# Score groups of 384, 512 and 384 columns, and turned weights split ahead of the clip of q features, in the linear-attention stage

## The chip, the cores and the metric

The kernel runs on one core of a Trainium2 chip. Its engines are called TensorE (PE in the profile, with its weight loads as PEld), VectorE (DVE), ScalarE (ACT), GpSimd (POOL) and SyncE (SP); each has its own queue of instructions, and they wait for one another on semaphores. The metric is the device time of one execution in microseconds; less is better.

## The reference

The program is one layer of the macaron kind on a tensor `x` of 4 sequences by 512 tokens by 256 features: half a feed-forward block, an attention, half a feed-forward block. A feed-forward block is itself an RMS-normed causal softmax attention with 16 heads of 128, followed by a mixture of 16 experts of which 6 are taken per token. The change lies in the attention between them, whose core is:

```
q, k, v = proj(Wq), proj(Wk), proj(Wv)              # per head: 512 tokens x 128
attn  = softmax(q k^T / sqrt(128)) in blocks of 64 tokens;   local = attn v
phi(z) = clip(elu(z * phi_scale + phi_bias) + 1, 0, 10)
S += phi(k)^T v ;  Z += sum phi(k)                   # block after block
glob  = phi(q) S / max(phi(q) Z, 1e-6)
x = x + (local + glob) @ Wo + bo
```

The scan over `S` and `Z` is computed as full rows of scores: `phi(q) phi(k)^T`, masked block-causally, divided by the row sum, to which the softmax of the local blocks is added; the sum is turned (transposed) and multiplied by `v`. All large products are made of three: each fp32 operand is split into a high part rounded to fp32r and a low rest, and hi*hi, hi*lo and lo*hi are added.

## The kernel before

There are eight phases between barriers: norm, softmax attention and experts of the first feed-forward block (tiles `f1...`), norm and linear attention (`an...`, `aa...`), and the second feed-forward block (`f2...`). `attention_phase` serves both kinds of attention; with `linear=True` it is the `aa` stage, from about 1265 to 2090 us.

The stage runs 4 groups of 4 heads. A group has 16 head steps (4 sequences by 4 heads). The loop body is written out for steps n = 2 to 17 and looped over three groups; the last group is written out again. Step n holds work of three heads at once: features of head n+1, scores of head n, and turning and the product with v of head n-1. Every engine has its own `step` function, whose order is the order of its queue:

- TensorE: project q and k of head n+1; scores of head n in three units; turn head n-1 (ten transposes); local scores of head n; project one tile of v; weights times v of head n-1. Steps 5, 9, 13 and 17 add the output projection, 48 products.
- The units of scores are `S_UNITS`, lists of row tiles; row tile i of a sequence has 128*(i+1) columns. `[[3], [2], [1, 0]]` is 512, 384, 256+128 columns. They lie in two PSUM banks, `LINEAR_BANK = [0, 1, 0]`: unit 2 goes where unit 0 was, and waits for VectorE to have read unit 0 (`a_read`, in `scores`). The local scores take bank 1 after unit 1 has been read.
- ScalarE: copy q and k out of PSUM; exp and relu of both (`feature_parts`, L817 and L818); the high part of the turned weights (`turned_hi`, L847); the high part of the q features (`q_features_hi`, L822); the high part of v (L802); four local exponentials (L839); the high part of the output (L854).
- VectorE: mask and row sums of the three units (`linear_weights`, L989); the reciprocal of the row sums (`invert_linear`, L1005); sum of the q features (`features` with j = 0, L955) and their clip at 10 (L960); the low part of the turned weights (`turned_lo`, L1015, three instructions); the local row maximum (`local_max`, L980); the low part of v (L926); sum, clip and low part of the k features (L955, L962, L964); the reciprocal of the local sums (`invert_local`, L1009); in the next step the low part of the output (L1021).
- GpSimd: multiply the four row tiles by the reciprocal (`normalise`, L556); the low part of the q features (`q_features_lo`, L583); multiply the local weights by theirs (L566) and add them to the diagonal tiles (L572) (`add_local`), which frees the turn of the next step (`normed`); in some steps the low part of the next group's weights (L548).

The semaphores which the argument needs: TensorE's turn waits for `normed`, its product with v for `t_split` (the low part of the turned weights), its first unit of scores for `phi_q_done` (GpSimd) and `phi_k_done` (VectorE, the low part of the k features). `q_features_hi` waits for the clip of q through `phi_step`.

Of the kernel before, what the change touches and what calls it, by code (L numbers as in the profile page):

```python
# [15 lines left out]
F32 = mybir.dt.float32  # L16
# [312 lines left out]
SPLIT_STEP = {12: "v", 13: "qk0", 14: "qk1", 15: "qk2", 16: "qk3", 2: "o"}  # L329
PROJ_BANKS, S_BANKS, T_BANKS = 2, 2, 3  # L330

S_UNITS = [[3], [2], [1, 0]]
SU = len(S_UNITS)

LINEAR_BANK, LOCAL_BANK = [0, 1, 0], 1

# [67 lines left out]
def attention_phase(nc, tag, linear, hT_hi, hT_lo, acc, weights, consts, side=None):  # L404
# [5 lines left out]


    ident, ident_bf, causal_bf, local_bf, block_mask, bo = consts
    (wqk_hi, wqk_lo, wv_hi, wv_lo, wo_hi, wo_lo, phi_sc), (w_loads, phi_load, w_views) = weights
    with ExitStack() as ctx:
        new_sem = ctx.enter_context(phase_semaphores(nc))
# [366 lines left out]
        def _(act):  # L782
# [73 lines left out]
            def step(g, n, last=False):  # L856
                scored = not last or n < STEPS
                projects = not last or n + 1 < STEPS
                if SPLIT_STEP.get(n) != "v":
                    split_piece(weights_hi, g, n, last)  # L860
                if scored and not linear:
                    exponents(g, n, 0)
                if projects:
                    qk_part(g, 0, n + 1)
                    if linear:
                        qk_part(g, 1, n + 1)
                        feature_parts(g, 0, n + 1)
                        feature_parts(g, 1, n + 1)
                if scored and not linear:
                    for unit in range(1, SU):  # L870
                        exponents(g, n, unit)
                if n >= 1 and (not last or n <= STEPS):
                    turned_hi(g, n - 1)
                if projects and linear:
                    q_features_hi(g, n + 1)
                if projects and not linear:
                    qk_part(g, 1, n + 1)
                b, t = v_unit(n)
                if not last or b < SEQS:
                    v_part(g, b, t, v_at(n))  # L880
                elif n == NO_V:
                    act.wait_ge(proj_hi, 3 * STEPS * g + k_at(n + 1) + 1)
                    act.sem_inc(proj_hi, 1)
                if SPLIT_STEP.get(n) == "v":
                    split_piece(weights_hi, g, n, last)
                if scored and linear:
                    local_exponents(g, n)
                if n >= 1 and (not last or n <= STEPS):
                    out_hi(g, n - 1)
# [24 lines left out]
        def _(dve):  # L914
# [33 lines left out]
                dve.tensor_tensor(acc[:, t:t + 2, :], bank.rearrange("p (t d) -> p t d", d=D),  # L948
                                  acc[:, t:t + 2, :], ALU.add).then_inc(o_added, 1)

            def features(g, j, n):

                at, u = (slice(None), j, n % 2, slice(None)), 2 * n + j
                dve.wait_ge(z_read, 2 * GROUP + 2 * STEPS * g + u + 1)
                dve.scalar_tensor_tensor(out=relu_z[:, j, :], in0=exp_z[:, j, :], scalar=1.0, in1=relu_z[:, j, :],  # L955
                                         op0=ALU.min, op1=ALU.add).then_inc(phi_step, 1)
                dve.wait_ge(phi_step, 4 * STEPS * g + 2 * u + 1)
                if j == 0:

                    dve.tensor_scalar(relu_z[:, 0, :], relu_z[:, 0, :], 10.0, None, ALU.min).then_inc(phi_step, 1)  # L960
                    return
                dve.tensor_scalar(phi_hi[at], relu_z[:, j, :], 10.0, None, ALU.min).then_inc(phi_step, 1)  # L962
                dve.wait_ge(phi_step, 4 * STEPS * g + 2 * u + 2)
                dve.scalar_tensor_tensor(out=phi_lo[at], in0=relu_z[:, j, :], scalar=10.0,  # L964
                                         in1=phi_hi[at].bitcast(F32), op0=ALU.min,
                                         op1=ALU.subtract).then_inc(phi_k_done, 1)

            def row_max(g, n, unit):
# [103 lines left out]
            def linear_step(g, n, last=False):  # L1072
                scored = not last or n < STEPS
                projects = not last or n + 1 < STEPS
                late_part(g, n, last)
                if projects:
                    qk_part(g, 0, n + 1)
                if scored:
                    linear_weights(g, n, 0)
                if projects:  # L1080
                    qk_part(g, 1, n + 1)
                if scored:
                    linear_weights(g, n, 1)
                    linear_weights(g, n, 2)
                    invert_linear(g, n)
                if projects:
                    features(g, 0, n + 1)
                if n >= 1 and (not last or n <= STEPS):
                    turned_lo(g, n - 1)
                if scored:  # L1090
                    local_max(g, n)
                v_step(g, n, last)
                if projects:
                    features(g, 1, n + 1)
                if scored:
                    invert_local(g, n)
                out_step(g, n)

            for pos, unit in enumerate(FIRST_UNITS):
# [2 lines left out]
                else:  # L1102
                    qk_part(0, "qk".index(unit[0]), 0)
                if linear and unit == ("k", 0):
                    features(0, 0, 0)
                    features(0, 1, 0)
            step = linear_step if linear else softmax_step
            step(0, 0)
            step(0, 1)
# [963 lines left out]
```

## Time and profile before

| | |
|---|---|
| median of three runs | 3317.9 us (3311.8 to 3320.23) |
| the profiled execution's own time | 3314.71 us |
| its span | 3312.9 us |
| mean granted TensorE clock | 0.958 |
| PE busy, share of the span | 2917.5 us, 88% |
| PEld | 2556.1 us, 77% |
| DVE | 2044.5 us, 62% |
| ACT | 1815.7 us, 55% |
| POOL | 1550.9 us, 47% |

Busy times are of the whole program. A row of the timeline gives the start in us from the span's start, the duration, the engine, the line of the code, what is written and read, and in brackets how long the engine had been idle and what ended that. The start of one matmul and the start of the next are apart by the time in which its columns stream; the duration shown is longer, since it ends when the last result is written.

### The profile page before, as it was taken

Reading aid. Unit: us, or ns where it says so; the run is one execution under the profiler, and the core shown is the slowest. Engines: PE = TensorE matmul, PEld = TensorE weight load, DVE = VectorE, ACT = ScalarE, POOL = GpSimd, SP = SyncE. Lnnn points to the kernel's source line nnn. Section 1 sums busy time; section 2 is a strip of 40 time slices with the busy share of each in tenths; the row PEclk is TensorE's granted clock in tenths of the full one; section 3 lists DMA queues with packets and bytes.
Section 4 is the critical chain, followed back from the end, with each engine's and each line's share of the span. In section 5 each row is a group of like instructions: output and inputs, shape, how many; then the busy total and the mean of one; then the engine's idle time right before and its main releaser. Section 6 shows DMA issues by size and latency. Waiting matters only on the chain. (4 is left out here: it accounts for less than half of the span.)

```text
span 3312.9 us, 60871 instructions
## 1 busy us (share of the span) xinstructions
PE 2917.5 (88%) x18186; PEld 2556.1 (77%) x18248; DVE 2044.5 (62%) x5416; ACT 1815.7 (55%) x4653; POOL 1550.9 (47%) x1910
## 2 busy tenths in 40 slices
PE   6999999987699908999999999599999999779991
PEld 4888888876699806887878888488888888668981
DVE  6555555557456637777777777555555555655663
ACT  4555555544466506676666676455555555446660
POOL 2535344442346666575565665223233232244675
PEclk9999999999999958999999999799999999989996
DMA  2202021112645530000000000000000000254563
GB/s 72 88 14 84 28 77 35 54 66 85 251 125 154 148 100 20 1 20 8 17 11 3 18 1 1 26 14 14 15 14 14 14 1 1 85 207 151 148 173 105
DMA packets 121610, 204.09 MB, mean 62 GB/s; under 512 B 22338, under 2 KB 94660, under 8 KB 114884
## 3 DMA queue, kind: packets, MB, share of 16 engines
q0 software_dynamic: 26752, 91.55, 9.1%
q1 hardware_dynamic: 58096, 75.23, 6.7%
q10 hardware_dynamic: 36436, 33.19, 3.0%
q8 instruction: 177, 2.90, 0.4%
q14 instruction: 149, 1.22, 0.1%
HBM read 140.13 MB, written 59.78 MB: 60 GB/s over the span
## 5 line engine op out<-in xcount | busy, mean ns | idle before, releaser
L556 POOL TENSOR_TENSOR f2at_e<-f2at_e,f2at_rden 128x512 f32<-128x512 f32 (+3 forms) x256 | 176.7, 722 | 477.8 <-DVE f2at_rden L998 477.8
L556 POOL TENSOR_TENSOR f1at_e<-f1at_e,f1at_rden 128x512 f32<-128x512 f32 (+3 forms) x256 | 176.6, 720 | 366.6 <-DVE f1at_rden L998 366.6
L556 POOL TENSOR_TENSOR aa_e<-aa_e,aa_rden 128x512 f32<-128x512 f32 (+3 forms) x256 | 212.6, 859 | 172.6 <-DVE aa_rden L1005 172.6
L829 ACT ACTIVATE f2at_e<-f2at_s_ps,f2at_nmax 128x512 f32<-128x512 f32 (+3 forms) x256 | 132.9, 526 | 126.9 <-DVE f2at_nmax L972 126.9
L829 ACT ACTIVATE f1at_e<-f1at_s_ps,f1at_nmax 128x512 f32<-128x512 f32 (+3 forms) x256 | 132.9, 525 | 126.2 <-DVE f1at_nmax L972 126.2
L989 DVE CUSTOM_DVE_ANT_0 aa_e<-aa_s_ps,block_mask 128x512 f32<-128x512 f32 (+3 forms) x256 | 115.5, 489 | 121.9 <-PE aa_s_ps L82 121.9
L1353 POOL DMA_INDIRECT f2m_zg<-zrows,f2m_rows x126 | 121.5, 964 | 119.7 <-DVE f2m_cw_tile L1838 93.0
L1353 POOL DMA_INDIRECT f1m_zg<-zrows,f1m_rows x126 | 120.6, 957 | 119.3 <-DVE f1m_cw_tile L1838 93.0
L972 DVE TENSOR_REDUCE f2at_nmax<-f2at_s_ps 128x1 f32<-128x512 f32 (+3 forms) x256 | 113.1, 483 | 100.7 <-PE f2at_s_ps L682 100.6
L972 DVE TENSOR_REDUCE f1at_nmax<-f1at_s_ps 128x1 f32<-128x512 f32 (+3 forms) x256 | 113.1, 483 | 100.3 <-PE f1at_s_ps L682 100.2
L1015 DVE TENSOR_TENSOR f2at_pt_lo<-f2at_t_ps,f2at_pt_hi 128x384 fp32r<-128x384 f32 (+1 forms) x192 | 103.7, 596 | 96.4 <-ACT f2at_pt_hi L847 96.4
L1015 DVE TENSOR_TENSOR f1at_pt_lo<-f1at_t_ps,f1at_pt_hi 128x384 fp32r<-128x384 f32 (+1 forms) x192 | 103.7, 596 | 96.4 <-ACT f1at_pt_hi L847 96.4
L1855 DVE TENSOR_TENSOR x<-x,f_y 128x256 f32<-128x256 f32 x192 | 81.2, 423 | 101.8 <-DMA f_y<-yrows,f1m_from_slot 51.5
L854 ACT ACTIVATE f2at_ao_hi<-f2at_pv_ps 128x512 fp32r<-128x512 f32 x64 | 38.3, 598 | 169.2 <-PE f2at_proj_ps L82 106.6
L854 ACT ACTIVATE f1at_ao_hi<-f1at_pv_ps 128x512 fp32r<-128x512 f32 x64 | 38.3, 599 | 167.8 <-PE f1at_proj_ps L82 106.6
L566 POOL TENSOR_TENSOR aa_loc<-aa_loc,aa_rden 128x512 f32<-128x512 f32 x64 | 66.7, 1042 | 125.9 <-DVE aa_rden L1009 125.9
L1831 DVE TENSOR_TENSOR f2m_zT_lo<-f2m_bank,f2m_zT_hi 128x256 fp32r<-128x256 f32 x126 | 53.5, 424 | 112.3 <-ACT f2m_zT_hi L1583 112.3
L1831 DVE TENSOR_TENSOR f1m_zT_lo<-f1m_bank,f1m_zT_hi 128x256 fp32r<-128x256 f32 x126 | 53.5, 424 | 111.1 <-ACT f1m_zT_hi L1583 110.7
L839 ACT ACTIVATE aa_loc<-aa_s_ps,aa_nmax 128x128 f32<-128x128 f32 x256 | 90.7, 366 | 53.0 <-DVE aa_nmax L980 53.0
L1362 POOL DMA_INDIRECT f_y<-yrows,f1m_from_slot x96 | 92.3, 962 | 46.5 <-issue 25.3
L1362 POOL DMA_INDIRECT f_y<-yrows,f2m_from_slot x96 | 92.3, 961 | 45.0 <-issue 24.1
L572 POOL TENSOR_TENSOR aa_e<-aa_e,aa_loc 128x128 f32<-128x128 f32 x256 | 109.8, 461 | 5.0
(489 smaller groups left out, 12056.9 us busy)
## 6 DMA issues: line engine op xcount, KB each, us to landing
wsplit<-f1at_split_cut POOLq DMA_DIRECT2D x16, 1088.0 KB, 5.3
f1m_ws<-wsplit SPq DMA_DIRECT2D x16, 1088.0 KB, 10.1
f2m_ws<-wsplit SPq DMA_DIRECT2D x16, 1088.0 KB, 10.1
yrows<-f1m_yo ACTq DMA_DIRECT2D x126, 128.0 KB
yrows<-f2m_yo ACTq DMA_DIRECT2D x126, 128.0 KB
f1at_split_raw<-wraw_in POOLq DMA_DIRECT2D x18, 608.0 KB, 6.3
wshared<-f1at_split_cut POOLq DMA_DIRECT2D x2, 1088.0 KB, 5.0
f1m_sh<-wshared SPq DMA_DIRECT2D x1, 2176.0 KB, 8.2
```

The source lines that it names most:

```text
L556: last = pool.tensor_tensor(w, w, rden[:, n % 2, int(linear), i:i + 1].to_broadcast([P, WIDTH[i]]), ALU.mult)
L572: last = pool.tensor_tensor(w, w, loc[:, n % 2, i, :], ALU.add)
L829: last = act.activation(e[:, buf, E_AT[i]:E_AT[i] + WIDTH[i]], s_ps[:, (SU * n + unit) % S_BANKS, start:start + WIDTH[i]], ACT.Exp, bias=n ...
L839: last = act.activation(loc[:, buf, i, :], s_ps[:, LOCAL_BANK, P * i:P * i + P], ACT.Exp, bias=nmax[:, buf, i:i + 1], accum_out=den[:, buf ...
L854: act.activation(ao_hi[:, n % GROUP, :], pv_ps[:, 0, :], ACT.Copy).then_inc(ao_hi_done, 1)
L972: last = dve.tensor_reduce(nmax[:, n % 2, i:i + 1], s_ps[:, (SU * n + unit) % S_BANKS, start:start + WIDTH[i]], AX.X, ALU.max, negate=True)
L989: last = dve.tensor_tensor_reduce(e[:, n % 2, E_AT[i]:E_AT[i] + WIDTH[i]], s_ps[:, LINEAR_BANK[unit], start:start + WIDTH[i]], block_mask[ ...
L1015: dve.tensor_tensor(pt_lo[:, at], t_ps[:, unit, 0:w], pt_hi[:, at].bitcast(F32), ALU.subtract).then_inc(t_split, 1)
L1353: pool.indirect_dma_start(out=zg[:, i % ZG, :], out_offset=None, in_=zrows[:, :], in_offset=bass.IndirectOffsetOnAxis(ap=rows[:, i:i + 1], ...
L1362: pool.indirect_dma_start(out=y[:, c % BACK, :], out_offset=None, in_=yrows[t // HALF][:, :], in_offset=bass.IndirectOffsetOnAxis(ap=from_ ...
L1831: dve.tensor_tensor(zT_lo[:, i % 2, :], bank[:, R_X[i % 2], 0:KT * P], zT_hi[:, i % 2, :].bitcast(F32), ALU.subtract).then_inc(x_split, 1)
L1855: dve.tensor_tensor(x[:, t, :], x[:, t, :], y[:, c % BACK, :], ALU.add).then_inc(x_summed, 1)
```

## The change

The linear stage gets units of its own, `[[2], [3], [1, 0]]`: 384, 512 and 384 columns. Banks and semaphore counts stay. On VectorE `features` is taken apart: the sum of q features stays where it was, the clip of q goes behind `turned_lo`, and the low part of the k features goes behind `invert_local`. On ScalarE `q_features_hi` goes behind the high part of v. TensorE's and GpSimd's orders are not touched, and no instruction is added or removed.

```
--- before.py
+++ after.py
@@ -329,8 +329,9 @@
 SPLIT_STEP = {12: "v", 13: "qk0", 14: "qk1", 15: "qk2", 16: "qk3", 2: "o"}
 PROJ_BANKS, S_BANKS, T_BANKS = 2, 2, 3
 
-S_UNITS = [[3], [2], [1, 0]]
-SU = len(S_UNITS)
+SOFTMAX_UNITS = [[3], [2], [1, 0]]
+LINEAR_UNITS = [[2], [3], [1, 0]]
+SU = len(SOFTMAX_UNITS)
 
 LINEAR_BANK, LOCAL_BANK = [0, 1, 0], 1
 
@@ -410,6 +411,7 @@
 
 
     ident, ident_bf, causal_bf, local_bf, block_mask, bo = consts
+    S_UNITS = LINEAR_UNITS if linear else SOFTMAX_UNITS
     (wqk_hi, wqk_lo, wv_hi, wv_lo, wo_hi, wo_lo, phi_sc), (w_loads, phi_load, w_views) = weights
     with ExitStack() as ctx:
         new_sem = ctx.enter_context(phase_semaphores(nc))
@@ -871,8 +873,6 @@
                         exponents(g, n, unit)
                 if n >= 1 and (not last or n <= STEPS):
                     turned_hi(g, n - 1)
-                if projects and linear:
-                    q_features_hi(g, n + 1)
                 if projects and not linear:
                     qk_part(g, 1, n + 1)
                 b, t = v_unit(n)
@@ -881,6 +881,8 @@
                 elif n == NO_V:
                     act.wait_ge(proj_hi, 3 * STEPS * g + k_at(n + 1) + 1)
                     act.sem_inc(proj_hi, 1)
+                if projects and linear:
+                    q_features_hi(g, n + 1)
                 if SPLIT_STEP.get(n) == "v":
                     split_piece(weights_hi, g, n, last)
                 if scored and linear:
@@ -948,21 +950,23 @@
                 dve.tensor_tensor(acc[:, t:t + 2, :], bank.rearrange("p (t d) -> p t d", d=D),
                                   acc[:, t:t + 2, :], ALU.add).then_inc(o_added, 1)
 
-            def features(g, j, n):
-
-                at, u = (slice(None), j, n % 2, slice(None)), 2 * n + j
-                dve.wait_ge(z_read, 2 * GROUP + 2 * STEPS * g + u + 1)
+            def feature_sum(g, j, n):
+                dve.wait_ge(z_read, 2 * GROUP + 2 * STEPS * g + 2 * n + j + 1)
                 dve.scalar_tensor_tensor(out=relu_z[:, j, :], in0=exp_z[:, j, :], scalar=1.0, in1=relu_z[:, j, :],
                                          op0=ALU.min, op1=ALU.add).then_inc(phi_step, 1)
-                dve.wait_ge(phi_step, 4 * STEPS * g + 2 * u + 1)
-                if j == 0:
-
-                    dve.tensor_scalar(relu_z[:, 0, :], relu_z[:, 0, :], 10.0, None, ALU.min).then_inc(phi_step, 1)
-                    return
-                dve.tensor_scalar(phi_hi[at], relu_z[:, j, :], 10.0, None, ALU.min).then_inc(phi_step, 1)
-                dve.wait_ge(phi_step, 4 * STEPS * g + 2 * u + 2)
-                dve.scalar_tensor_tensor(out=phi_lo[at], in0=relu_z[:, j, :], scalar=10.0,
-                                         in1=phi_hi[at].bitcast(F32), op0=ALU.min,
+
+            def q_features(g, n):
+                dve.wait_ge(phi_step, 4 * (STEPS * g + n) + 1)
+                dve.tensor_scalar(relu_z[:, 0, :], relu_z[:, 0, :], 10.0, None, ALU.min).then_inc(phi_step, 1)
+
+            def k_features(g, n):
+                dve.wait_ge(phi_step, 4 * (STEPS * g + n) + 3)
+                dve.tensor_scalar(phi_hi[:, 1, n % 2, :], relu_z[:, 1, :], 10.0, None, ALU.min).then_inc(phi_step, 1)
+
+            def k_features_lo(g, n):
+                dve.wait_ge(phi_step, 4 * (STEPS * g + n) + 4)
+                dve.scalar_tensor_tensor(out=phi_lo[:, 1, n % 2, :], in0=relu_z[:, 1, :], scalar=10.0,
+                                         in1=phi_hi[:, 1, n % 2, :].bitcast(F32), op0=ALU.min,
                                          op1=ALU.subtract).then_inc(phi_k_done, 1)
 
             def row_max(g, n, unit):
@@ -1084,16 +1088,21 @@
                     linear_weights(g, n, 2)
                     invert_linear(g, n)
                 if projects:
-                    features(g, 0, n + 1)
+                    feature_sum(g, 0, n + 1)
                 if n >= 1 and (not last or n <= STEPS):
                     turned_lo(g, n - 1)
+                if projects:
+                    q_features(g, n + 1)
                 if scored:
                     local_max(g, n)
                 v_step(g, n, last)
                 if projects:
-                    features(g, 1, n + 1)
+                    feature_sum(g, 1, n + 1)
+                    k_features(g, n + 1)
                 if scored:
                     invert_local(g, n)
+                if projects:
+                    k_features_lo(g, n + 1)
                 out_step(g, n)
 
             for pos, unit in enumerate(FIRST_UNITS):
@@ -1102,8 +1111,11 @@
                 else:
                     qk_part(0, "qk".index(unit[0]), 0)
                 if linear and unit == ("k", 0):
-                    features(0, 0, 0)
-                    features(0, 1, 0)
+                    feature_sum(0, 0, 0)
+                    q_features(0, 0)
+                    feature_sum(0, 1, 0)
+                    k_features(0, 0)
+                    k_features_lo(0, 0)
             step = linear_step if linear else softmax_step
             step(0, 0)
             step(0, 1)
```

## Rows read from the trace of the kernel before

**Rows 1.** The page's head.

```profile
span 3312.9 us, 60871 instructions
```

**Rows 2.** Windows: span, then busy time (instructions) of PE PEld DVE ACT POOL, clock, DMA.

```profile
1285.00:2079.00 794.00, 747.17 (x4461) 645.78 (x4521) 603.81 (x1405) 530.79 (x1278) 495.31 (x664) 0.99 0.03 9
```

**Rows 3.** Waits of the stage, 1285 to 2079: total us, times, longest.

```profile
PEld aa_pv_ps L80 <- issue: 40.5, 59, 2.3
...
PEld aa_s_ps L80 <- DVE aa_den L989: 36.6, 62, 0.6
```

**Rows 4.** Timeline of PE, one plain step: start, us, engine, line, tiles.

```profile
1606.35 0.45 PE L80 MATMUL aa_proj_ps<-aa_hT_hi,aa_wqk_hi 128*128 128x512 f32 x1
...
1609.60 0.39 PE L82 MATMUL aa_s_ps<-aa_phi_hi,aa_phi_lo 128*128 128x512 f32 x1
...
1609.83 0.33 PE L80 MATMUL aa_s_ps<-aa_phi_hi 128*128 128x384 f32 x1
...
1610.18 0.34 PE L82 MATMUL aa_s_ps<-aa_phi_hi,aa_phi_lo 128*128 128x384 f32 x1
...
1610.79 0.38 PE L80 MATMUL aa_s_ps<-aa_phi_hi 128*128 128x256 f32 x1 [0.27 <-DVE aa_den L989]
...
1611.53 1.28 PE L705 MATMUL aa_t_ps<-ident,aa_e 128*128 128x128 f32 x10
...
1614.91 0.40 PE L82 MATMUL aa_proj_ps<-aa_wv_hi,aa_hT_lo 128*128 128x512 f32 x1
...
1615.33 0.47 PE L80 MATMUL aa_pv_ps<-aa_pt_hi,aa_v_hi 128*128 128x512 f32 x1
...
1617.26 0.45 PE L80 MATMUL aa_proj_ps<-aa_hT_hi,aa_wqk_hi 128*128 128x512 f32 x1
```

**Rows 5.** Timeline of DVE, the same step.

```profile
1607.13 0.43 DVE L962 TENSOR_SCALAR aa_phi_hi<-aa_relu_z 128x512 fp32r<-128x512 f32 x1
...
1608.20 0.17 DVE L1009 RECIPROCAL aa_rden<-aa_den 128x4 f32<-128x4 f32 x1
...
1610.03 0.69 DVE L989 CUSTOM_DVE_ANT_0 aa_e<-aa_s_ps,block_mask 128x512 f32<-128x512 f32 x1 [1.09 <-PE aa_s_ps L82]
...
1610.65 0.08 DVE L989 DVE_READ_ACCUMULATOR2_ANT aa_den<- 128x1 f32 x1
...
1612.71 0.69 DVE L955 SCALAR_TENSOR_TENSOR aa_relu_z<-aa_exp_z,aa_relu_z 128x512 f32<-128x512 f32 x1
...
1613.44 1.15 DVE L960 TENSOR_SCALAR aa_relu_z<-aa_relu_z 128x512 f32<-128x512 f32 x1
...
1614.51 1.61 DVE L1015 TENSOR_TENSOR aa_pt_lo<-aa_t_ps,aa_pt_hi 128x512 fp32r<-128x512 f32 x3
```

**Rows 6.** Timeline of ACT, the same step.

```profile
1612.49 1.38 ACT L847 ACTIVATE aa_pt_hi<-aa_t_ps 128x512 fp32r<-128x512 f32 x3
...
1614.62 0.63 ACT L822 ACTIVATE aa_phi_hi<-aa_relu_z 128x512 fp32r<-128x512 f32 x1 [0.75 <-DVE aa_relu_z L960]
...
1615.34 0.60 ACT L802 ACTIVATE aa_v_hi<-aa_proj_ps 128x512 fp32r<-128x512 f32 x1
```

**Rows 7.** Timeline of POOL, the same step.

```profile
1608.45 1.04 POOL L566 TENSOR_TENSOR aa_loc<-aa_loc,aa_rden 128x512 f32<-128x512 f32 x1 [1.90 <-DVE aa_rden L1009]
...
1609.57 1.72 POOL L572 TENSOR_TENSOR aa_e<-aa_e,aa_loc 128x128 f32<-128x128 f32 x4
...
1616.17 1.29 POOL L583 TENSOR_TENSOR aa_phi_lo<-aa_relu_z,aa_phi_hi 128x512 fp32r<-128x512 f32 x1
```

**Rows 8.** Groups of POOL by form in the stage: busy us, mean ns.

```profile
L556 POOL TENSOR_TENSOR aa_e<-aa_e,aa_rden 128x512 f32<-128x512 f32 x63 | 87.1, 1383 | 167.5 <-DVE aa_rden L1005 167.5
```

**Rows 9.** Timeline of PEld in step 13 of the first group.

```profile
1435.50 0.19 PEld L80 LDWEIGHTS aa_pv_ps<-aa_pt_hi,aa_v_hi 128*128 128x128 f32 x1 [2.31 <-issue]
```

**Rows 10.** Timeline of all engines in step 6 of the first group.

```profile
1348.21 1.04 POOL L556 TENSOR_TENSOR aa_e<-aa_e,aa_rden 128x512 f32<-128x512 f32 x1 [7.28 <-DVE aa_rden L1005]
...
1348.40 1.40 DVE L955 SCALAR_TENSOR_TENSOR aa_relu_z<-aa_exp_z,aa_relu_z 128x512 f32<-128x512 f32 x1 [0.27 <-issue]
```

## The prediction

> **What bounds the kernel now.** I read the page for the whole, the windows and the waits for the one stage that the change touches, and then, engine by engine, the timelines of one plain step of it, since a stage of 64 near equal steps is decided by what is late in one. The span is 3312.9 us [rows 1]; of it the stage's 794 us between its first and last turn can change, and there PE is busy 747.2 of 794 us at a granted clock of 0.99 [rows 2]. Busy PE includes the tails of products, so the issue times tell more. A plain step takes 1617.26 - 1606.35 = 10.91 us [rows 4]. I call 1606.35, where the projection of q starts, step time 0. PE stands still in two places of it:
> - before unit 2 of the scores. Unit 1 issues its last product at 1610.18; 384 columns stream in about 0.17 us (1610.01 would follow 1609.83 by that, and three of them fill 1609.83 to 1610.35), so PE is free at 1610.35 and goes on at 1610.79: 0.44 us. What it waits for is VectorE's reading of unit 0 (the row sum is read at 1610.65, taking 0.08) [rows 4, 5]. The waits show it 62 times [rows 3].
> - before the product with v. The last product of project_v issues at 1614.91 and streams 0.23 us (1609.83 less 1609.60); PE goes on at 1615.33, 0.19 us late, and the first product after the pause is some 0.08 us longer: 0.27 us. It waits for the first low part of the turned weights, which VectorE starts at 1614.51, behind the 1.15 us clip [rows 4, 5]. It occurs in 59 steps [rows 3].
>
> The second wait is longer in special steps. In step 13, where GpSimd's split of the next v weights sits ahead of its work, the weight load before the product with v waits 2.31 us instead of the 0.43 usual there (of which 0.27 is lost) [rows 9]: about 1.9 us more, in three of four groups. In step 6 GpSimd comes to the multiply of the row tiles at 1348.21, ahead of the sum of q features at 1348.40, which then takes 1.40 us instead of 0.69 [rows 5, 10], and the turned weights are late by some 0.85 us more, again in three groups.
>
> **The groups of columns.** Unit 0 becomes 384 wide. It issues from step time 2.79 (1609.14, two products of 0.23 before 1609.60) and its last product at 3.14; VectorE started 0.43 us after the last product's issue before (1610.03 less 1609.60), of which 0.05 goes with the shorter product: 3.51. The 512-column read took 0.62 us to the reading of the sum; at the ratio of the columns, with a fixed part, 384 take 0.48, so the sum is read by 4.07 and PE could have it at 4.13. PE is busy with 384 + 512 columns until 4.00 either way. So the wait falls from 0.44 to 0.13 us: **0.31 gained** a step. The bounds: 0.44 if the rest is hidden, 0 if VectorE started late; it stood idle 1.09 us before its first read [rows 5], so I take 0.31. VectorE's second read is now the 512-column one, but it ends at 4.9 and the third unit's columns come at 5.06. So the reciprocal and all behind it comes 0.32 earlier: the sum of q features starts at 6.04 rather than 6.36 (1612.71).
>
> **The clip behind the turned weights.** ScalarE's high parts start at 6.14 and take 1.38 us for three [rows 6], the first being ready near 6.75. VectorE is free of the sum at 6.65. So the first low part starts near 6.80 instead of 8.16 and ends near 7.5; PE comes to the product with v at 8.79 - 0.31 = 8.48. The wait is gone with a microsecond to spare: **0.27 gained** in every step, down to 0 only if that microsecond is lost. With both, PE alone would need 10.91 - 0.31 - 0.27 = 10.33 us a step.
>
> **What is late next.** Two moves lie on a ring that does not belong to PE alone. Follow it from the turn (step time 5.18 before, 4.87 if PE is on time):
> - turn to the last product of project_v is 3.38 + 0.40 us (1614.91 less 1611.53, and its duration), 8.65. There ScalarE makes the high part of v, and only then of q: 0.5 us later, so 9.16 to 9.79. (Before, q's went ahead of v's, 1614.62 and 1615.34 [rows 6].)
> - GpSimd's low part of q, 1.26 us net of the overlap (1.29 [rows 7]): 9.86 to 11.12. VectorE's sum of k is ready near 9.90, with both inputs in SBUF, and such an instruction stands while GpSimd's runs: sum of k ends near 11.7, clip of k (0.43, 1607.13) near 12.1, the reciprocal 0.17 behind it. Before, the reciprocal stood behind k's low part as well, at 1608.20, that is 12.76. So it gains 0.6 us of VectorE's queue.
> - k's low part now starts 0.1 us behind the reciprocal, at 12.15, and GpSimd's multiply of the local weights comes at 12.29, second. It is the same meeting as that of the sum of q and the first multiply of the row tiles: 63 of these take 1383 ns on the mean [rows 8], where the multiply of the same form took 1.04 alone (1348.21 [rows 10]). So about 0.4 is added: 12.70 to 13.72 in effect, and with 0.08 between and four additions of 1.72 (1609.57 [rows 7]) the tiles are ready at 15.52. Before, they were at 1611.29, so 4.94 + 10.91 = 15.85, 0.2 us ahead of the turn.
>
> The next turn starts near 15.58, against 10.33 + 4.87 = 15.20 for PE. As the ring starts at the turn, a late turn pushes all of it, and the step takes 15.58 - 4.87 = **10.71 us**. The gain of a plain step is 0.20, not 0.58. Bounds: 0.58 (PE bound) and -0.26 (below). k's low part ends at 12.84 + 0.38 = 13.22, PE's first unit wants it at 10.71 + 2.79 = 13.50: that wait isn't felt. ScalarE's local exponentials end near 11.6 and the reciprocal wants them at 12.4: not felt either. ScalarE's and VectorE's remaining moves change only places inside this ring; the clip of q may stretch to 1.15 us wherever it meets GpSimd, but v's high part is as late.
>
> The page SBUF — State Buffer of the Trainium skill (Who interferes with whom) says that a VectorE instruction with two SBUF inputs and a GpSimd one that reads SBUF block each other fully, the first to issue going first. By that rule the ring is 10.71 as computed; if the two only shared, GpSimd's multiply would stay at 1.04, the ring would be 10.3, and the sum would be that of the PE bound case. The trace agrees with the rule: 1.38 against 1.04.
>
> **The sum.** 63 turns to turns: 34 plain, 0.20 each, 6.8. Six in which GpSimd splits q and k weights, 11.0 us before, GpSimd's ring longer by these: 0.1 each, 0.6. Four with the split of Wo (2.36 us on GpSimd), which stay GpSimd's: 0.2 each, 0.8. Three step-6 ones: 0.20 + 0.85 = 1.05 each, 3.2. Thirteen with the output projection, whose 48 products give GpSimd's ring 5.6 us of slack, so that PE's whole 0.57 counts: 7.4. Three step-13 ones: 0.57 and of the 1.9 us what is not GpSimd's meeting with the sum of q, I take 1.2: 1.8 each, 5.4. Together 24.2 us: 3314.7 - 24.2 = 3290.5 for the profiled execution, and as the median of three lay 3.2 above that one, 3293 or so. I say 3293.
>
> **The rivals.**
> - *PE bound.* GpSimd gets the port early enough or the ring has slack that I don't see; plain steps take 10.33. For it: the tiles were ready 0.2 us before the turn until now. Against: the second hold, above. 34 x 0.38 + 6 x 0.4 + 3 x 0.38 = 16.5 more: 3276.
> - *Plain steps gain nothing.* The ring was as long as the step already and keeps 10.91; only the steps with slack and the odd ones gain: 24.2 - 6.8 - 0.6 - 0.8 - 0.6 = 15.4: 3302.
> - *GpSimd wins the meeting.* If the multiply of the local weights issues before k's low part, as in step 6 the row multiply did before the sum [rows 10], k's low part waits for its end: 12.29 + 1.04 + 0.57 = 13.90, and PE waits for it at unit 0: ring 13.96 - 2.79 = 11.17, 0.26 worse than before in plain steps. -8.8 - 1.0 + 0.8 + 1.8 + 7.4 + 5.4 = 5.6 gained: 3312. Against it: the two are 0.14 us apart and VectorE won the like meeting in most of 63 steps, by the mean of 1383 ns [rows 8].
> - *Slower: the local exponentials hold the k features.* k's low part is queued behind a reciprocal that waits for ScalarE, and it didn't wait for it before. Queued behind it are k's low part, the low part of the output and the next unit reads; PE's first unit waits for the first. It decides once the exponentials end more than 0.85 us later than my 11.6, each microsecond beyond costs one in 43 steps. The gain is eaten at 1.4 us late; at 2 us late 1.13 x 43 - 24 = 25 lost: 3342. For it: ScalarE has q's high part in front of them now. Against: in the old order they had idled after ScalarE's copy of v, which ended at 1615.94.
>
> **How the numbers follow.** The forecast 0.50, PE bound 0.20, nothing in plain steps 0.13, GpSimd wins 0.11, slower 0.06. A change of 0.3%, 10 us, is what this measurement can tell from none: faster is below 3308 and takes the first three, 0.83; same 0.11; slower 0.06. The range starts below PE bound, with the full 1.9 of step 13 and unit 2's last 0.13 (13 us of the stage at most), at 3269, and ends at 3310, which leaves out most of the last two.
>
> **What would show it.** In the timeline of a plain step: 384, 512, 384 columns with the pause before unit 2 near 0.1; no pause before the product with v; the first low part of the turned weights right behind the sum of q; a pause of 0.3 to 0.4 before the turn, ended by GpSimd's additions, that was not there; the multiply of local weights at 1.4 us instead of 1.04; a step of 10.7. The waits of PEld on the read of unit 0 fall from 36.6 us, those before the product with v from 40.5 to a few, and new ones for GpSimd appear at the turn. I am wrong if the turn doesn't wait, if PE waits at unit 0 for the k features, or if the granted clock of the stage leaves 0.99.

## The result and the profile after

The changed kernel takes 3294.03 us at the median of four runs (3289.41 to 3297.2) against 3315.99 us of the kernel before, timed on the same chip: a ratio of 0.9931, 95% interval 0.9914 to 0.9947, some 22 us less. Timed again among the experiments it gave 0.9949 (0.9929 to 0.9969). 3293 us had been predicted. The sum came out; its largest but one term, that of the plain steps, did not, and that is the interesting part.

The page of the changed kernel, its first lines:

```profile
span 3295.4 us, 60871 instructions
...
PE 2920.0 (89%) x18186; PEld 2562.1 (78%) x18248; DVE 2071.7 (63%) x5416; ACT 1805.8 (55%) x4653; POOL 1582.0 (48%) x1910
```

The span is 17.5 us shorter than that of the profile before [rows 1]. TensorE's busy time is nearly the same; VectorE's and GpSimd's are 27 and 31 us longer, since some of their instructions now stand longer, as the rows below show. The window from the first to the last turns of the stage (columns as in [rows 2]):

```profile
1285.00:2060.00 775.00, 742.06 (x4454) 647.00 (x4516) 633.13 (x1404) 519.05 (x1276) 523.74 (x663) 0.99 0.03 9
```

Measured exactly, from the first transpose of the first turn to that of the last, the stage went from 791.3 to 773.7 us: 17.6 us, all of the difference of the spans. The granted clock is 0.99 as before.

The waits of the stage (total us, times, longest us), which answer to [rows 3]:

```profile
POOL aa_phi_lo L585 <- ACT aa_phi_hi L824: 37.1, 56, 1.0
...
PEld aa_s_ps L80 <- DVE aa_den L993: 24.6, 61, 0.6
...
PE aa_t_ps L707 <- POOL aa_e L574: 17.4, 48, 3.9
...
PEld aa_pv_ps L80 <- issue: 7.1, 11, 1.3
```

Both waits of the prediction fell: that on unit 0 from 36.6 to 24.6 us, that before the product with v from 40.5 in 59 steps to 7.1 in 11. Two are new. GpSimd waits 37.1 us for ScalarE's high part of the q features, and TensorE waits for GpSimd's additions before the turn in 48 of the steps, 17.4 us in all; 3.9 us of that is a single wait near the stage's end.

TensorE's timeline in a plain step that starts at 1600.14, to set beside [rows 4]:

```profile
1603.93 0.40 PE L82 MATMUL aa_s_ps<-aa_phi_hi,aa_phi_lo 128*128 128x512 f32 x1
...
1604.29 0.39 PE L80 MATMUL aa_s_ps<-aa_phi_hi 128*128 128x256 f32 x1
...
1605.52 1.31 PE L707 MATMUL aa_t_ps<-ident,aa_e 128*128 128x128 f32 x10 [0.33 <-POOL aa_e L574]
...
1609.16 0.39 PE L80 MATMUL aa_pv_ps<-aa_pt_hi,aa_v_hi 128*128 128x512 f32 x1
...
1616.39 0.87 PE L707 MATMUL aa_t_ps<-ident,aa_e 128*128 128x128 f32 x6 [0.28 <-POOL aa_e L574]
```

Unit 2 begins at 1604.29, 0.13 us after the 512-column unit has streamed (1603.93 plus 0.23). The product with v follows project_v without a pause. The pause is now before the turn: the last product of unit 2 issues at 1604.92, the turn at 1605.52, 0.60 us later, where before the two were 0.11 us apart. So the turn is 0.49 us late; the 0.33 in brackets is less, as it counts only from the modelled end of the last product. From turn to turn it is 1616.39 - 1605.52 = 10.87 us. It was 10.91 before.

VectorE in the same step, to set beside [rows 5]:

```profile
1606.21 0.69 DVE L955 SCALAR_TENSOR_TENSOR aa_relu_z<-aa_exp_z,aa_relu_z 128x512 f32<-128x512 f32 x1
...
1606.94 1.62 DVE L1019 TENSOR_TENSOR aa_pt_lo<-aa_t_ps,aa_pt_hi 128x512 fp32r<-128x512 f32 x3
...
1608.48 0.42 DVE L960 TENSOR_SCALAR aa_relu_z<-aa_relu_z 128x512 f32<-128x512 f32 x1
...
1609.99 0.69 DVE L928 TENSOR_TENSOR aa_v_lo<-aa_proj_ps,aa_v_hi 128x512 fp32r<-128x512 f32 x1 [0.49 <-ACT aa_v_hi L804]
...
1610.60 1.79 DVE L955 SCALAR_TENSOR_TENSOR aa_relu_z<-aa_exp_z,aa_relu_z 128x512 f32<-128x512 f32 x1
...
1612.42 0.43 DVE L964 TENSOR_SCALAR aa_phi_hi<-aa_relu_z 128x512 fp32r<-128x512 f32 x1
...
1612.77 0.17 DVE L1013 RECIPROCAL aa_rden<-aa_den 128x4 f32<-128x4 f32 x1
...
1612.89 0.69 DVE L968 SCALAR_TENSOR_TENSOR aa_phi_lo<-aa_relu_z,aa_phi_hi 128x512 fp32r<-128x512 f32 x1
```

The first low part of the turned weights starts at 1606.94, step time 6.80. The clip of q takes 0.42 instead of 1.15 us. But the sum of k features at 1610.60 takes 1.79 us instead of 0.77, for GpSimd's low part of q runs from 1610.56. ScalarE and then GpSimd, beside [rows 6] and [rows 7]:

```profile
1609.36 0.60 ACT L804 ACTIVATE aa_v_hi<-aa_proj_ps 128x512 fp32r<-128x512 f32 x1 [1.69 <-PE aa_proj_ps L82]
...
1609.85 0.63 ACT L824 ACTIVATE aa_phi_hi<-aa_relu_z 128x512 fp32r<-128x512 f32 x1
```

```profile
1610.56 1.29 POOL L585 TENSOR_TENSOR aa_phi_lo<-aa_relu_z,aa_phi_hi 128x512 fp32r<-128x512 f32 x1 [0.83 <-ACT aa_phi_hi L824]
...
1613.02 1.46 POOL L568 TENSOR_TENSOR aa_loc<-aa_loc,aa_rden 128x512 f32<-128x512 f32 x1 [1.18 <-DVE aa_rden L1013]
...
1614.56 1.71 POOL L574 TENSOR_TENSOR aa_e<-aa_e,aa_loc 128x128 f32<-128x128 f32 x4
```

The high part of q waits behind that of v, GpSimd waits 0.83 us for it, and its multiply of the local weights takes 1.46 us instead of 1.04, having come 0.13 us after VectorE's low part of k at 1612.89.

Here is the whole ring of that step, link by link, each from a row above: turn to high part of v 3.84; to high part of q 0.49; to GpSimd's low part 0.71; its duration 1.29; the sum of k, once GpSimd has let go, and its completion 0.57; clip of k to reciprocal 0.35; to the multiply 0.25; the multiply 1.46; 0.08; the additions 1.71; to the turn 0.12. The sum is 10.87 us.

### The profile page after: what moved, and what is told of

The parts are those of the page before. It is cut to its first block and busy times, and to the rows that moved or that the text cites. A ratio compares the mean times of both kernels' runs of the same rounds, so it can differ in the third digit from the quotient of the medians.

```text
span 3295.4 us, 60871 instructions
## 1 busy us (share of the span) xinstructions
PE 2920.0 (89%) x18186; PEld 2562.1 (78%) x18248; DVE 2071.7 (63%) x5416; ACT 1805.8 (55%) x4653; POOL 1582.0 (48%) x1910
## 5 line engine op out<-in xcount | busy, mean ns | idle before, releaser
L993 DVE CUSTOM_DVE_ANT_0 aa_e<-aa_s_ps,block_mask 128x384 f32<-128x384 f32 (+3 forms) x256 | 120.6, 490 | 73.6 <-PE aa_s_ps L82 65.6
L955 DVE SCALAR_TENSOR_TENSOR aa_relu_z<-aa_exp_z,aa_relu_z 128x512 f32<-128x512 f32 x128 | 159.4, 1245 | 7.0 <-ACT aa_relu_z L820 6.2
L568 POOL TENSOR_TENSOR aa_loc<-aa_loc,aa_rden 128x512 f32<-128x512 f32 x64 | 93.0, 1454 | 72.8 <-DVE aa_rden L1013 72.8
L80 PE MATMUL f1at_proj_ps<-f_hT_hi,f1at_wqk_hi 128*128 128x512 f32 x256 | 112.0, 438 | 0.1
```

The costliest lines, as they stand in the source:

```text
L80: pe.matmul(out, a_hi, b_hi, start=first, stop=False, skip_group_check=shared_bank)
L568: pool.tensor_tensor(loc[:, n % 2, :, :], loc[:, n % 2, :, :], rden[:, n % 2, 0, :].unsqueeze(2).to_broadcast([P, TPS, P]), ALU.mult).then ...
L993: last = dve.tensor_tensor_reduce(e[:, n % 2, E_AT[i]:E_AT[i] + WIDTH[i]], s_ps[:, LINEAR_BANK[unit], start:start + WIDTH[i]], block_mask[ ...
```

## The experiments

In the table a step's length is the time from its turn to the next; "with output" is the median of steps 5 and 9, which hold the output projection, and "plain" that of the 33 steps that are left without these, steps 3 and 13, the turns of the loop, steps 6, 15 and 16 of the groups in the loop and the last two, and the stage is from first to last turn of the profiled execution. Steps 3, 6 and 13 are those of the three groups in the loop. Two values of step 13 leave out slower ones: the kernel before also has one of 20.0 us and the groups of columns alone two of 19.9, each with 3.4 us in which TensorE's granted clock was at the lower of its two levels (1.2 and not 2.4 GHz). The ratio is to the kernel before in the same batch of runs.

| kernel | plain | step 3 | step 6 | step 13 | with output | stage | ratio (95%) |
|---|---|---|---|---|---|---|---|
| before | 10.91 | 12.0 | 11.76 | 18.5 | 16.63 | 791.3 | 1 |
| changed | 10.86 | 11.66 | 11.43 | 17.37 | 16.09 | 773.7 | 0.9931 (0.9914, 0.9947) |
| changed, again | 10.86 | 11.64 | 11.42 | 17.38 | 16.08 | 771.7 | 0.9949 (0.9929, 0.9969) |
| groups of columns only | 10.63 | 11.96 | 11.54 | 18.3 | 16.19 | 779.2 | 0.9963 (0.9952, 0.9974) |
| order only | 10.86 | 11.65 | 11.43 | 17.67 | 16.39 | 777.8 | 0.9953 (0.9937, 0.9969) |
| ScalarE's order back | 10.43 | 11.66 | 11.43 | 17.39 | 16.08 | 760.2 | 0.9910 (0.9894, 0.9927) |
| low part of k back | 11.16 | 11.95 | 11.72 | 17.36 | 16.09 | 784.0 | 0.9974 (0.9962, 0.9985) |
| sum and clip of k ahead of v | 10.91 | 11.92 | 11.73 | 17.39 | 16.07 | 778.0 | 0.9961 (0.9948, 0.9973) |
| sum and clip ahead, ScalarE back | 10.91 | 11.91 | 11.71 | 17.37 | 16.05 | 778.1 | 0.9958 (0.9944, 0.9972) |
| sum and clip ahead, weights split early | 10.91 | 10.38 | 11.69 | 16.09 | 16.06 | 779.8 | 0.9946 (0.9929, 0.9962) |
| sum of k alone ahead | 10.36 | 11.23 | 11.02 | 17.38 | 16.06 | 752.2 | 0.9876 (0.9857, 0.9895) |
| sum of k alone ahead, ScalarE back | 10.37 | 11.25 | 11.02 | 17.37 | 16.06 | 752.5 | 0.9872 (0.9854, 0.9891) |

**Theory and rival.** The theory is the ring, the closed chain of waits just listed: it and not TensorE's work plus its pauses sets the length of a plain step of the changed kernel. The rival is the plainer reading, that each pause of TensorE is worth its own length and each of the two parts brings its own.

**The groups of columns alone.** The kernel before, with one list of its own for the linear stage:

```
+LINEAR_UNITS = [[2], [3], [1, 0]]
...
+    S_UNITS = LINEAR_UNITS if linear else SOFTMAX_UNITS
```

> The kernel before with the score groups of 384, 512, 384 columns alone; all orders as before. Ring theory (the changed kernel's plain step of 10.86 us is a ring over GpSimd that begins at the turn and holds ScalarE's high part of v ahead of that of q, so the reorder itself keeps plain steps long): without the reorder VectorE's whole row of work is only 0.3 us earlier, the tiles are ready near step time 15.6, and a plain step takes about 10.55 us, less than the changed kernel's 10.86; steps with the output projection gain 0.3 to 0.5 instead of 0.55, step 13 and step 6 little: the stage about 20 us shorter, 3295 us, the same as with both parts. Rival (two waits of TensorE, each worth its own length): 0.27 of the wait before the product with v stays in each plain step and the parts add up, so this one alone gives about half of the whole, 11 us: 3305 us, with plain steps no shorter than the changed kernel's.

A plain step took 10.63 us, shorter than with both parts. That the ring foresaw (10.55), and the rival excluded. The whole came to 0.9963, some 12 us, nearer to the rival's 11 than to my 20. Of the stage's 12.1 us the plain steps brought 7.8, where 10.55 us each would have brought 12. Steps 5 and 9 gained 0.44 each, as said; steps 15 and 16 gained nothing, and the three steps 13 together lost 1.0 us, as two of them and only one before fell on the lower clock. So the length of a plain step is what tells the two theories apart here, and not the whole.

**The order alone.** The changed kernel with 512, 384, 384 columns.

```
-LINEAR_UNITS = [[2], [3], [1, 0]]
+LINEAR_UNITS = [[3], [2], [1, 0]]
```

> The changed kernel with score groups of 512, 384, 384 columns as before; only the reorder of VectorE and ScalarE stays. Ring theory: the ring begins at the turn and does not hold the units of scores, so a plain step stays at 10.87 us and TensorE merely waits before unit 2 instead of before the turn; the steps with the output projection give 0.27 each, step 13 about 1.1 and step 6 0.3: 8 to 12 us off the kernel before, 3305. Rival (each wait worth its own length): plain steps lose the 0.31 of the units against the changed kernel and come to 11.1 us, about as slow as before or slower: 3316.

10.86 us in a plain step, the same as with the new columns; the rival's 11.1 is out. So in plain steps of the changed kernel the groups of columns bring nothing at all: their 0.3 us passes into the pause before the turn. Where the output projection gives the ring slack, they do count, 16.39 against 16.09. The whole came to 0.9953, some 16 us off and not 8 to 12. The runs cannot tell it from that of the changed kernel, whose 0.9949 and 0.9931 overlap with it; the stage is 4 to 6 us longer. The two parts alone take 12.1 and 13.5 us off the stage and together 17.6: they do not add.

**ScalarE's order back.** In `step` of ScalarE:

```
                 if n >= 1 and (not last or n <= STEPS):
                     turned_hi(g, n - 1)
+                if projects and linear:
+                    q_features_hi(g, n + 1)
...
-                if projects and linear:
-                    q_features_hi(g, n + 1)
```

> The changed kernel with ScalarE's order as before: the high part of the q features ahead of that of v. VectorE's new order and the groups of columns stay. Ring theory: GpSimd can start the low part of q as soon as it has ended the four row multiplies, about 0.8 us earlier, the ring no longer begins at the turn, and a plain step takes 10.45 us: some 16 us below the changed kernel, 3278. Rival (the ring's length is set by VectorE's clip and sum of k waiting for the port, whatever ScalarE does): plain steps stay at 10.86 us, 3294, as v's high part is merely later by 0.6 us.

10.43 us, so ScalarE's order did hold plain steps, and the rival is out. The whole is 0.9910, 3283 us where 3278 was said, and once more in another batch 0.9897 (0.9881, 0.9913).

> The changed kernel with ScalarE's order as before, once more and in five rounds, as the version that is to beat both kernels: plain steps of 10.4 to 10.5 us and a ratio near 0.991 to the kernel before.

VectorE's group of the two sums of features, and TensorE's wait before the turn, in this kernel:

```profile
L955 DVE SCALAR_TENSOR_TENSOR aa_relu_z<-aa_exp_z,aa_relu_z 128x512 f32<-128x512 f32 x120 | 95.3, 794 | 1.7 <-ACT aa_relu_z L820 0.8 <-issue 0.8
```

```profile
PE aa_t_ps L707 <- POOL aa_e L574: 3.5, 14, 0.4
```

The sums take 794 ns on the mean, from 1274 in the changed kernel, so the one of k is hardly held any more, and the turn waits 3.5 us in all, from 13.5 in the changed kernel (both in the window 1285 to 2040).

**The low part of k back.** On VectorE `k_features_lo` directly behind `k_features`, ahead of `invert_local`:

```
+                    k_features_lo(g, n + 1)
                 if scored:
                     invert_local(g, n)
-                if projects:
-                    k_features_lo(g, n + 1)
```

> The changed kernel with the low part of the k features ahead of the reciprocal of the local sums again, as before. Ring theory: the reciprocal comes 0.72 us later, GpSimd's multiply of the local weights is no longer held (1.04 us instead of 1.46), so the ring grows by 0.3: plain steps of 11.15 us, slower than those of the kernel before (10.91), some 11 us above the changed kernel, 3305. Rival (the held multiply costs as much as the earlier reciprocal gives, the move does nothing): plain steps 10.86, 3294.

11.16 us and 3304 us, as the ring had it. GpSimd's multiply of the local weights, and the wait before the turn:

```profile
L568 POOL TENSOR_TENSOR aa_loc<-aa_loc,aa_rden 128x512 f32<-128x512 f32 x60 | 62.4, 1040 | 113.5 <-DVE aa_rden L1013 113.5
```

```profile
PE aa_t_ps L707 <- POOL aa_e L574: 26.9, 46, 0.7
```

The multiply is back at 1040 ns, not held by VectorE, and yet the turn waits longer, 26.9 us where the changed kernel has 13.5 in the same window. So the move is worth 0.3 us a plain step in spite of the hold that it causes, and without it the reorder would have made plain steps slower than before.

**Sum and clip of k ahead of the low part of v.** VectorE stood idle for 0.49 us before the low part of v, so I filled the hole:

```
+                if projects:
+                    feature_sum(g, 1, n + 1)
+                    k_features(g, n + 1)
                 v_step(g, n, last)
-                if projects:
-                    feature_sum(g, 1, n + 1)
-                    k_features(g, n + 1)
```

> The changed kernel with VectorE's sum and clip of the k features ahead of the low part of v, where VectorE stood idle 0.49 us. Ring theory: the sum of k then meets only GpSimd's last row multiply and is over before GpSimd begins the low part of q, the reciprocal of the local sums is bound by ScalarE's exponentials alone, the ring falls to about 10.0 us and TensorE's own work sets the step: 10.35 us, with no pause before the turn; 20 us below the changed kernel, 3274. Rival (something that doesn't run over VectorE's k features holds the turn): plain steps stay at 10.86, 3294.

10.91 us and 0.9961: a miss. The rows of one step, all engines:

```profile
1611.57 1.40 POOL L585 TENSOR_TENSOR aa_phi_lo<-aa_relu_z,aa_phi_hi 128x512 fp32r<-128x512 f32 x1 [0.30 <-ACT aa_phi_hi L824]
...
1611.85 1.40 DVE L964 TENSOR_SCALAR aa_phi_hi<-aa_relu_z 128x512 fp32r<-128x512 f32 x1
...
1613.16 0.68 DVE L928 TENSOR_TENSOR aa_v_lo<-aa_proj_ps,aa_v_hi 128x512 fp32r<-128x512 f32 x1
...
1613.90 0.50 PE L80 MATMUL aa_proj_ps<-aa_hT_hi,aa_wqk_hi 128*128 128x512 f32 x1 [0.24 <-DVE aa_v_lo L928]
```

The sum was through, but GpSimd's low part of q issued at 1611.57, the clip of k at 1611.85, and the clip stood for 1.40 us. The low part of v, behind it in VectorE's queue, came at 1613.16, and TensorE's projection of k waited for it, since it is what frees the PSUM bank. The third product of k's projection had issued at 1613.26, so the next would have followed at 1613.49; it came at 1613.90, 0.41 us late. It is so in most steps:

```profile
PE aa_proj_ps L80 <- DVE aa_v_lo L928: 10.0, 39, 0.4
```

The pause before the turn is gone, as I said; another ring, over the bank, took its place.

**The same with ScalarE's order back.** The last edit and that of ScalarE above together.

> The same, and ScalarE's order as before (high part of q ahead of that of v). Each of the two alone shortens the ring. By the order in which instructions ask for the port the two together are worse than either: GpSimd's low part of q is ready early, waits behind the sum of k and takes the port before the clip of k, which then stands 1.25 us with the low part of v and the reciprocal behind it: plain steps of 10.67 us, between the changed kernel and the two single ones, 3286. Rival (savings add, TensorE is the floor): 10.33 us, 3272.

10.91 us and 0.9958. Savings do not add, but my 10.67 left out the bank: TensorE waits for it in 46 steps.

```profile
PE aa_proj_ps L80 <- DVE aa_v_lo L928: 17.1, 46, 1.2
```

**The split of the next weights earlier.** On GpSimd, `split_piece(weights_lo, ...)` between `q_features_lo` and `add_local`, on top of the version with sum and clip of k ahead and ScalarE's changed order:

```
                 if linear and (not last or n + 1 < STEPS):
                     q_features_lo(g, n + 1)
+                if linear:
+                    split_piece(weights_lo, g, n, last)
                 if linear and (not last or n < STEPS):
                     add_local(g, n)
-                split_piece(weights_lo, g, n, last)
+                if not linear:
+                    split_piece(weights_lo, g, n, last)
```

> The first of these, with GpSimd's split of the next weights between the low part of q and the multiply of the local weights instead of at the end of the step, where it holds VectorE's clamp of the row sums. Theory (step 13's pause before the product with v is that hold): step 13 falls from 17.4 to 16.1 us, step 3 from 11.65 to 11.2, plain steps stay as in the first: 6 us below it. Rival (step 13 is long by the late start of the sum of q features, which would stay): step 13 stays above 17.

Step 13 fell from 17.4 to 16.09 us: what made it longer than other steps with the output projection was the hold of the clamp of the row sums by GpSimd's 2.37 us subtraction, and it is gone. The clamp in step 13 of the first group, in the kernel before, the changed one and this one:

```profile
1430.73 1.20 DVE L1003 TENSOR_SCALAR aa_den<-aa_den 128x4 f32<-128x4 f32 x1
```

```profile
1427.96 1.68 DVE L1007 TENSOR_SCALAR aa_den<-aa_den 128x4 f32<-128x4 f32 x1
```

```profile
1426.44 0.17 DVE L1010 TENSOR_SCALAR aa_den<-aa_den 128x4 f32<-128x4 f32 x1
```

Step 3 fell from 11.92 to 10.38. But it was given back one step ahead, where the subtraction now lies in front of the multiply of the local weights:

```profile
1299.14 2.57 POOL L550 TENSOR_TENSOR aa_wo_lo<-aa_raw_vo,aa_wo_hi 128x1024 fp32r<-128x1024 f32 x1
```

Steps 2 and 12 went from 10.9 to 12.3, and the stage is 1.7 us longer than without this edit. The ratios, 0.9946 and 0.9961, lean the other way and their intervals overlap, so the whole shows neither a gain nor a loss; the 6 us that I had put do not show.

**The sum of k alone ahead.**

```
+                if projects:
+                    feature_sum(g, 1, n + 1)
                 v_step(g, n, last)
                 if projects:
-                    feature_sum(g, 1, n + 1)
                     k_features(g, n + 1)
```

> The changed kernel with VectorE's sum of the k features alone ahead of the low part of v; the clip of k stays behind it. Theory (moving both failed because the clip met GpSimd's low part of q and the low part of v, behind it, kept TensorE's PSUM bank): the sum now meets the last row multiply only, the low part of v follows at once, the clip waits for GpSimd's low part of q but only some 0.6 us of VectorE's queue is behind it: plain steps of 10.4 us, 3280. Rival (the port between the two engines is simply fuller and each meeting moves the loss elsewhere): plain steps of 10.8 to 10.9, 3294.

10.36 us, the stage 752.2 us and the whole 0.9876: 41 us below the kernel before and some 20 below the changed one. VectorE's clip and sums:

```profile
L964 DVE TENSOR_SCALAR aa_phi_hi<-aa_relu_z 128x512 fp32r<-128x512 f32 x60 | 58.7, 979 | 0.1
...
L955 DVE SCALAR_TENSOR_TENSOR aa_relu_z<-aa_exp_z,aa_relu_z 128x512 f32<-128x512 f32 x120 | 95.7, 797 | 1.7 <-ACT aa_relu_z L820 0.8 <-issue 0.8
```

The clip of k still meets GpSimd's low part of q (979 ns on the mean, from 443 in the changed kernel), but the sums don't (797 ns, from 1274), and the low part of v is no longer behind the clip.

**And ScalarE's order back as well.**

> The same, with ScalarE's order as before as well. Theory: TensorE is at its floor in both, so nothing is left to add: plain steps of 10.4 us, within 3 us of the version with ScalarE's order alone restored. Rival (savings add): below 10.3.

10.37 us and 0.9872, not different from the last. In neither kernel does TensorE wait before the turn in more than 12 steps, and 10.36 us is within 0.03 of the 10.33 that the prediction gave for TensorE alone, so I take it that TensorE's own work sets plain steps in both. One thing was said wrongly: against the changed kernel with ScalarE's order alone restored, in the same batch 0.9897, the stage is 7 us shorter and not within 3, since steps 3, 6, 15 and 16 gained too (11.25 against 11.66, 11.02 against 11.43, 10.36 against 10.70). The first edit, moving one call on VectorE, is enough.

**The changed kernel again.**

> The changed kernel itself, unaltered, on the chip of these runs, as their measure: plain steps of 10.86 us and a ratio of 0.993 to the kernel before, by every theory.

It gave the 10.86 us, and 0.9949: its two ratios lie 6 us apart, and their intervals overlap.

## Why the prediction was right, and where it was not

- *TensorE's two pauses.* Unit 2: 0.31 us gained a step was foreseen, and the pause is 0.13 us as it said. The product with v: the pause is gone, with the first low part at step time 6.80 as computed. In steps with the output projection the two count in full: 16.63 to 16.09 us, 0.54 where 0.57 was said.
- *What is late next.* The ring over ScalarE's v, GpSimd's q, VectorE's k and GpSimd's additions is there, link for link, and the pause before the turn with it: 0.38 us by the computed times (15.58 less 15.20), 0.49 measured.
- *The step that failed: the plain step's 0.20.* The ring was put at 10.71 us and measured 10.87, so 0.05 of the 0.20 was left, and 33 plain steps brought 1.9 us instead of 6.8. No link was missing; four were put a little short: turn to v's high part 3.84 for 3.79, GpSimd's low part in full at 1.29 and not 1.26, the held multiply 1.46 for 1.43, the additions to the turn 0.12 for 0.06. A difference of two near equal numbers carries the errors of all the links.
- *Step 6.* 1.05 us each was said and 0.33 measured, 1.0 for 3.2 us together. I let the late sum of q features cost nothing any more, as the product with v no longer waits for it. It does not, but the clip does, and behind the clip, the ring. The rows of step 6 of the first group of the changed kernel, VectorE's and ScalarE's:

```profile
1347.08 1.40 DVE L955 SCALAR_TENSOR_TENSOR aa_relu_z<-aa_exp_z,aa_relu_z 128x512 f32<-128x512 f32 x1 [0.27 <-ACT aa_relu_z L820]
```

```profile
1350.41 0.63 ACT L824 ACTIVATE aa_phi_hi<-aa_relu_z 128x512 fp32r<-128x512 f32 x1 [0.46 <-DVE aa_relu_z L960]
```

The sum takes 1.40 us as in [rows 10], and the high part of q waits 0.46 us for the clip, which it does not in a plain step. GpSimd's low part of q then starts 5.57 us after the turn instead of 5.04. The step is 11.43, longer than a plain one by 0.57. Why the sum comes late there and not in the written-out last group, whose step 6 takes 10.76 us, no run shows.
- *Step 13.* 5.0 us for 5.4, but the agreement is luck. Some 1.5 of the 5.0 is a step of the profile before of 20.0 us, longer than its two like of 18.5: TensorE had stood idle 1.9 us before its product with v there, and then its granted clock was at the lower level, 1.2 GHz, for 3.4 us (0.94 of full speed over 1630 to 1660). At equal clock a step 13 gained 1.14 us where 1.8 was said. What the working had not priced is the hold of the clamp: it now comes earlier against GpSimd's subtraction and is held for 1.68 us instead of 1.20, and only the run with the split of the weights moved takes it away.
- *Step 3, and those with a split of q and k weights.* 1.4 us for 0.8, and 0.8 for 0.6.
- *Steps with the output projection.* 7.4 was said for thirteen and 6.9 measured, in twelve, as there are no more. It is not 0.57 each: the three at the turn of the loop over the groups gained 1.0 us in all and the first of them nothing (18.62 and 18.61; TensorE stood idle there for 2.27 us against 1.67 before), while the last one, in the written-out group, gained 1.7. The last two steps of the stage brought the 0.6 us that is left.
- *The sum.* 24.2 was said, 17.6 measured in the profiles, and 22 between the medians of the runs. The two large misses, 5 us in plain steps and 2 in steps 6, were both on the side of too much gain; step 3 and steps 15 and 16 gave 0.8 more than said. The profiled execution of the changed kernel is the slowest of its four, and the second timing gave 17 us, so the agreement of the total with the first median to a microsecond is luck.
- *The rivals.* Not PE bound, by the pause before the turn. "Plain steps gain nothing" (3302) was closer for plain steps than the forecast, though not for the rest. "GpSimd wins the meeting" did not come: the multiply of the local weights was held in nearly all steps (1453 ns on the mean). "Slower" did not come either: the local exponentials were ready at 1611.87, 0.9 us before the reciprocal at 1612.77. No run makes GpSimd's multiply issue first with the low part of k waiting behind it, so the price that the prediction gave for that meeting is not shown.

So the change is worth what it is for steps 13 and those with the output projection: 12 of the 17.6 us. In a plain step it took 0.58 us of pauses from TensorE and gave 0.53 back as another. With the groups of columns alone a plain step is 0.23 us shorter than with both parts.

## What to carry to other kernels

When a wait on the busiest engine is removed, follow the chain that starts at its next wait through every engine round to itself, and price each link in full, with what it stands for when VectorE and GpSimd meet. A difference of near equal lengths needs each link to a few hundredths of a microsecond. Here either of two orders, ScalarE's and that of VectorE's sum of k, held plain steps 0.4 to 0.5 us long, and mending the second nearly doubled the gain of the whole (17 to 22 us became 41). A move that makes an operand early is not free for what is behind it in the queue: fill a hole with the instruction that fits it (the sum of k), not with the group it belongs to (sum and clip).

## What the runs showed of the hardware that was not expected

- Where an instruction of VectorE and one of GpSimd meet, a lead of 0.04 to 0.3 us decides, and the one that issued second stands: a clip of 512 columns took 0.42, 1.15 and 1.40 us by the place at which it met GpSimd, a sum of 512 columns 0.69 to 1.79. The Trainium skill's page SBUF — State Buffer (Who interferes with whom) says that the one to issue first has the shared ports for its whole instruction and the other is blocked until then. These rows agree: the sum of 1.79 us issued 0.04 us behind a GpSimd instruction of 1.29 us and ended 0.54 us after it.
- A clamp of 4 columns, 0.17 us alone, was held for 1.20 us behind GpSimd's weight split in step 13 of the kernel before and for 1.68 us in the changed one; moving that split away took 1.3 us off the step.
- Between two GpSimd instructions issued back to back, VectorE's waiting one got its turn: the 1.15 us clip of the kernel before, from 1613.44 [rows 5], ended 0.3 us after this multiply, while three more GpSimd multiplies were queued.

```profile
1612.87 1.43 POOL L556 TENSOR_TENSOR aa_e<-aa_e,aa_rden 128x512 f32<-128x512 f32 x1 [1.58 <-DVE aa_rden L1005]
```
